# A gated cross-attention and mixture-of-experts block on one core: the way back of the picked rows in exact bf16 parts, another load order, and a last pair in two banks

**Profile.** One profiled execution on the slowest core, in us unless ns is written; L12 is line 12 of the kernel. 1 busy time (PEld: TensorE's weight loads), 2 busy tenths in 40 slices (PEclk: granted clock), 3 DMA queues, 4 the chain that ended last, 5 costly groups with the idle time before them and its releaser, 6 DMA issues.

```text
span 60.2 us, 1231 instructions
## 1 busy us (share of the span) xinstructions
PE 54.4 (90%) x370; PEld 45.6 (76%) x370; DVE 38.9 (65%) x165; ACT 24.3 (40%) x72; POOL 21.8 (36%) x51
## 2 busy tenths in 40 slices
PE   4995999999999999999999999999399999999900
PEld 1363598797989899986799998879187998999600
DVE  0038989999893979222289898736225758777850
ACT  0532738868898242255522222244252402223100
POOL 4404069989929969940020534340000000000000
PEclk9999999999999999999999999999999999999999
DMA  0699991000000000000000001687100000000354
GB/s 0 153 281 263 320 371 61 0 0 0 0 16 0 0 0 0 0 0 5 0 0 0 0 0 40 229 261 208 62 0 0 0 11 0 0 0 0 92 143 120
DMA packets 4695, 3.97 MB, mean 66 GB/s; under 512 B 336, under 2 KB 4560, under 8 KB 4688
## 3 DMA queue, kind: packets, MB, share of 16 engines
q1 hardware_dynamic: 4112, 3.47, 18.3%
q10 hardware_dynamic: 576, 0.41, 2.7%
HBM read 3.36 MB, written 0.52 MB: 65 GB/s over the span
## 4 chain that ended last, share of the span: by engine, by line
PE 53%; DVE 14%; DMA 14%; SPq 10%; issue 4%; ACT 1%; DVEq 0%
PE bank L936 14%; PE bank L937 14%; DMA x_sb<-in_x_dram 8%; PE bank L950 8%; DMA tile_w<-in_routed_w_dram 6%; SPq L307 5%; PE bank L965 4%; PE bank L1028 3%; DVE xn L589 3%; DVE stats L573 2%; PE bank L908 2%; DVE final L752 2%; SPq L301 2%; SPq L310 2%; SPq L300 2%
## 5 line engine op out<-in xcount | busy, mean ns | idle before, releaser
L485 ACT ACTIVATE silu_t<-bank 128x256 f32<-128x256 f32 x24 | 9.2, 385 | 20.2 <-PE bank L937 18.8
L716 DVE TENSOR_TENSOR hid<-silu_t,bank 128x256 f32<-128x256 f32 x24 | 10.0, 419 | 8.7 <-ACT silu_t L485 5.5
L950 PEld LDWEIGHTS bank<-shared_sb,hid 128*128 128x128 f32 x64 | 9.2, 191 | 1.3 <-issue 0.4
L950 PE MATMUL bank<-shared_sb,hid 128*128 128x128 f32 x64 | 10.1, 281 | 0.0
L936 PE MATMUL bank<-x2nT,shared_sb 128*128 128x256 f32 x32 | 9.6, 383 | 0.0
L937 PE MATMUL bank<-x2nT,shared_sb 128*128 128x256 f32 x32 | 9.5, 379 | 0.0
L937 PEld LDWEIGHTS bank<-x2nT,shared_sb 128*128 128x128 f32 x32 | 6.1, 190 | 0.8
L965 PEld LDWEIGHTS bank<-tile_w,hid 128*128 128x128 f32 x32 | 4.5, 191 | 0.6 <-DVE hid L716 0.2
L936 PE MATMUL bank<-x2nT,tile_w 128*128 128x256 f32 x16 | 4.9, 390 | 0.0
L936 PEld LDWEIGHTS bank<-x2nT,shared_sb 128*128 128x128 f32 x32 | 4.8, 191 | 0.1
L367 POOL TENSOR_SCALAR x2g<-x,mean_var,rstd 128x128 f32<-128x128 f32 x6 | 4.7, 799 | 0.3
(11 more groups left out here) (146 smaller groups left out, 98.5 us busy)
## 6 DMA issues: line engine op xcount, KB each, us to landing
tile_w<-in_routed_w_dram SPq DMA_DIRECT2D x6, 192.0 KB, 3.3
shared_sb<-in_shared_w_dram SPq DMA_DIRECT2D x1, 768.0 KB, 6.5
out_dram<-final SPq DMA_DIRECT2D x3, 128.0 KB, 1.9
x_sb<-in_x_dram SPq DMA_DIRECT2D x2, 128.0 KB, 4.0
ctx_sb<-in_ctx_dram SPq DMA_DIRECT2D x2, 128.0 KB, 4.0
x_sb<-in_x_dram SPq DMA_DIRECT2D x1, 256.0 KB, 4.9
ctx_sb<-in_ctx_dram SPq DMA_DIRECT2D x1, 256.0 KB, 5.2
params<-in_attn_params_dram ACTq DMA_DIRECT2D x1, 201.0 KB, 2.8
```

What stands on the lines that cost most here:

```text
L485: nc.scalar.activation(silu_t[:, k % 3, :], bank[UP_BANK[k % 3]][:, 0:256], ACT.Silu).then_inc(silu_ready, 1)
L716: nc.vector.tensor_tensor(hid[:, k % 3, :], silu_t[:, k % 3, :], bank[UP_BANK[k % 3]][:, 256:512], ALU.mult)\
L950: last = nc.tensor.matmul(dst[:, c * P:(c + 1) * P], hid[:, k % 3, i * P:(i + 1) * P], w3s[:, j, :], start=(j == 0 and c == 0), stop=(j == ...
```

**Starting point.**

| what | value |
|---|---|
| time, median of 3 (lowest to highest) | 62.55 us (61.9 to 62.68) |
| the profiled execution: its own time | 61.95 us |
| the profiled execution: its span | 60.2 us |
| TensorE (PE) busy | 54.4 us, 90% of the span |
| VectorE (DVE) busy | 38.9 us, 65% |
| ScalarE (ACT) busy | 24.3 us, 40% |
| GpSimd (POOL) busy | 21.8 us, 36% |
| chain that ended last, by engine | PE 53%; DVE 14%; DMA 14%; SyncE's queue 10% |

**Computes.**

```python
def swiglu(x, w1, w2, w3):
    return silu(x @ w1) * (x @ w2) @ w3

x = x + tanh(g_xattn) * cross_attention(layernorm(x), ctx)      # 8 blocks of 128 x 128
xn = layernorm(x)
shared = swiglu(xn, shared_w1, shared_w2, shared_w3)            # 128 -> 512 -> 128
scores = sigmoid(xn @ router_w)                                 # 16 experts
top = top_k(scores + expert_bias, 2)
gates = sum(one_hot(top) * scores[top])
routed = sum_e swiglu(xn, routed_w1[e], routed_w2[e], routed_w3[e]) * gates[:, e]
out = x + tanh(g_ffn) * (shared + routed)
```

**Modification.**

- The way back of the picked rows. The picked outputs of the four experts lie in 128 rows, 32 for each expert, with zeros where a slot does not belong to the expert. A new fp32 matmul (`sum_picked`) sums the four into 32 rows and writes that sum three times, into 96 rows. From the sum three bf16 parts are made, whose sum is the fp32 number: the first by ScalarE's copy to bf16, the rest by VectorE's subtraction, the second part by GpSimd's copy to bf16, the third by VectorE. `return_picked` is then eight bf16 matmuls of 96 rows deep, where it was eight fp32 matmuls of 128. The turned one-hot is bf16 with 96 rows too. GpSimd makes the summing matrix `slot_sum` early.
- The order of the weight loads: first dense expert, the four picked experts, second dense expert. It was the two dense ones, then the four picked.
- The order of the work on TensorE, VectorE and ScalarE from the first dense chunk on: `pick_up` goes behind the second slot turn, a down- and an up-projection; `return_picked` goes to just ahead of the up-projection of the third chunk of the second dense expert, where it stood ahead of that of the fourth chunk of the first; the sums of both sum banks into `acc` come after all four `add_first`.
- The last chunk goes block by block: the up-projections of its two blocks go to two banks of their own, each with its own silu, product and down-projection. The first of these banks is a sum bank, so it waits for `add_summed(0)`.

```diff
--- before.py
+++ after.py
@@ -39,6 +39,8 @@
     DENSE = TOP
     STRIPS = 4
     SLOTS = 32
+    PARTS = 3
+    ROWS = PARTS * SLOTS
     LISTED = DENSE + STRIPS
     SHARED = G * HJ
     FIRST = SHARED
@@ -52,6 +54,7 @@
     SUM_BANK = (4, 3)
     Y_BANK = (5, 0, 5, 0, 5, 0, 2, 7)
     LAST_BANK = 6
+    LAST_UP_BANK = (1, 4)
     PICK_BANK = 2
     TURN_BANK = (0, 5)
 
@@ -142,7 +145,7 @@
         running = sb("running", [P, B], BF16)
         slot = sb("slot", [P, B])
         slot_hot = sb("slot_hot", [P, B, SLOTS])
-        slot_hot_bf = sb("slot_hot_bf", [P, B, STRIPS, SLOTS], BF16)
+        slot_hot_bf = sb("slot_hot_bf", [P, B, PARTS, SLOTS], BF16)
         key_total = sb("key_total", [P, 8], I32)
         over_part = sb("over_part", [P, 8])
         over_sum = sb("over_sum", [P, 1])
@@ -158,7 +161,11 @@
         pick_hid = sb("pick_hid", [P, P])
         pick_hidT = sb("pick_hidT", [P, P])
         pick_y = sb("pick_y", [P, D])
-        slot_hotT = sb("slot_hotT", [P, B, P])
+        slot_sum = sb("slot_sum", [P, PARTS, SLOTS])
+        y_rest = sb("y_rest", [ROWS, D])
+        y_second = sb("y_second", [ROWS, D], BF16)
+        y_parts = sb("y_parts", [ROWS, D], BF16)
+        slot_hotT = sb("slot_hotT", [ROWS, B, P], BF16)
         unlisted = sb("unlisted", [P, E])
         late = sb("late", [P, B])
         left = sb("left", [P, B, E])
...
@@ -310,7 +324,7 @@
             _, listed = nc.values_load_multi_w_load_instructions(
                 listed_expert[0:1, :], engines=[mybir.EngineType.SP], min_val=0, max_val=E - 1,
                 skip_runtime_bounds_check_because="four bits")
-            for i in range(LISTED):
+            for i in (0, *range(DENSE, LISTED), *range(1, DENSE)):
                 load_expert(i, listed[i])
 
             for g in range(G - 1):
@@ -398,6 +412,8 @@
                 pool.wait_ge(pick_consts_ready, 2 + i)
                 pool.tensor_tensor(slot_ident[:, :], slot_ident[:, :], ident[:, i * SLOTS:(i + 1) * SLOTS], ALU.add)\
                     .then_inc(pick_consts_ready, 1)
+            pool.wait_ge(pick_consts_ready, 2 + STRIPS)
+            pool.tensor_copy(slot_sum[:, :, :], slot_ident[:, None, :].to_broadcast([P, PARTS, SLOTS])).then_inc(slot_sum_ready, 1)
             pool.memset(over_weight[:, 0:DENSE], -1.0).then_inc(pick_consts_ready, 1)
             pool.memset(over_weight[:, DENSE:8], 0.0).then_inc(pick_consts_ready, 1)
             pool.wait_ge(pick_consts_ready, 4 + STRIPS)
@@ -428,7 +444,9 @@
             pool.wait_ge(slot_hot_ready, 1)
             for t in range(2):
                 pool.tensor_copy(slot_hot_bf[:, 4 * t:4 * t + 4, :, :],
-                                 slot_hot[:, 4 * t:4 * t + 4, None, :].to_broadcast([P, 4, STRIPS, SLOTS])).then_inc(slot_hot_bf_ready, 1)
+                                 slot_hot[:, 4 * t:4 * t + 4, None, :].to_broadcast([P, 4, PARTS, SLOTS])).then_inc(slot_hot_bf_ready, 1)
+            pool.wait_ge(y_rest_ready, 1)
+            pool.tensor_copy(y_parts[SLOTS:2 * SLOTS, :], y_rest[SLOTS:2 * SLOTS, :]).then_inc(y_middle_ready, 1)
 
         @block.scalar
         def _(act):
@@ -531,21 +549,29 @@
                 silu(k)
             def copy_slots(t):
                 act.wait_ge(slot_hot_turned, t + 1)
-                nc.scalar.copy(slot_hotT[:, 4 * t:4 * t + 4, :].rearrange("p b s -> p (b s)"), bank[TURN_BANK[t]][:, :])\
+                nc.scalar.copy(slot_hotT[:, 4 * t:4 * t + 4, :].rearrange("p b s -> p (b s)"), bank[TURN_BANK[t]][0:ROWS, :])\
                     .then_inc(slot_hotT_ready, 1)
 
             act.wait_ge(picked_done, 1)
             nc.scalar.copy(picked[:, :], pick_bank[:, 0:D + E]).then_inc(picked_ready, 1)
             copy_slots(0)
             silu(FIRST)
+            copy_slots(1)
+            silu(FIRST + 1)
             act.wait_ge(pick_up_done, 1)
             nc.scalar.activation(pick_silu[:, :], pick_bank[:, 0:P], ACT.Silu).then_inc(pick_silu_ready, 1)
-            copy_slots(1)
-            silu(FIRST + 1)
+            silu(FIRST + 2)
             act.wait_ge(pick_y_done, 1)
             nc.scalar.copy(pick_y[:, :], pick_bank[:, 0:D]).then_inc(pick_y_ready, 1)
-            for k in range(FIRST + 2, CHUNKS):
+            silu(FIRST + 3)
+            act.wait_ge(y_summed, 1)
+            nc.scalar.copy(y_parts[:, :], pick_bank[0:ROWS, 0:D]).then_inc(y_first_ready, 1)
+            for k in range(SECOND, CHUNKS - 1):
                 silu(k)
+            for i in range(2):
+                act.wait_ge(up_done, CHUNKS + i)
+                act.wait_ge(hid_ready, CHUNKS - 3)
+                nc.scalar.activation(silu_t[:, (CHUNKS - 1) % 3, i * P:(i + 1) * P], bank[LAST_UP_BANK[i]][:, 0:P], ACT.Silu).then_inc(silu_ready, 1)
 
             act.wait_ge(final_ready[G - 1], 1)
             act.dma_start(o_dram[:, B - 1, :], final[:, B - 1, :]).then_inc(stored, 16)
@@ -705,6 +731,16 @@
                 dve.wait_ge(pick_hid_turned, 1)
                 nc.vector.tensor_copy(pick_hidT[:, :], pick_bank[:, 0:P]).then_inc(pick_hidT_ready, 1)
 
+            def part_picked():
+
+                dve.wait_ge(y_first_ready, 1)
+                nc.vector.tensor_tensor(y_rest[:, :], pick_bank[0:ROWS, 0:D], y_parts[:, :], ALU.subtract).then_inc(y_rest_ready, 1)
+                dve.wait_ge(y_rest_ready, 1)
+                nc.vector.tensor_copy(y_second[2 * SLOTS:ROWS, :], y_rest[2 * SLOTS:ROWS, :]).then_inc(y_second_ready, 1)
+                dve.wait_ge(y_second_ready, 1)
+                nc.vector.tensor_tensor(y_parts[2 * SLOTS:ROWS, :], y_rest[2 * SLOTS:ROWS, :], y_second[2 * SLOTS:ROWS, :], ALU.subtract)\
+                    .then_inc(y_last_ready, 1)
+
             def gate_dense():
                 dve.wait_ge(dense_part_ready, DENSE)
                 step(nc.vector.reduce_sum(dense_gate[:, :], dense_part[:, :, :, :].rearrange("p i b e -> p (i b) e"), AX))
@@ -716,32 +752,31 @@
                 nc.vector.tensor_tensor(hid[:, k % 3, :], silu_t[:, k % 3, :], bank[UP_BANK[k % 3]][:, 256:512], ALU.mult)\
                     .then_inc(hid_ready, 1)
 
+            def share_last():
+                for i in range(2):
+                    dve.wait_ge(silu_ready, CHUNKS + i)
+                    dve.wait_ge(down_done, CHUNKS - 3)
+                    nc.vector.tensor_tensor(hid[:, (CHUNKS - 1) % 3, i * P:(i + 1) * P], silu_t[:, (CHUNKS - 1) % 3, i * P:(i + 1) * P],
+                                            bank[LAST_UP_BANK[i]][:, P:2 * P], ALU.mult).then_inc(hid_ready, 1)
+
             def add_first(g):
                 k = FIRST + g
                 dve.wait_ge(down_done, k + 1)
-                if g >= 2:
-                    dve.wait_ge(sum_added, 2)
                 for i in range(2):
                     b = 2 * g + i
-                    base = x2 if g < 2 else acc
-                    nc.vector.scalar_tensor_tensor(acc[:, b, :], bank[Y_BANK[k - FIRST]][:, i * D:(i + 1) * D], dense_gate[:, b:b + 1], base[:, b, :],
+                    nc.vector.scalar_tensor_tensor(acc[:, b, :], bank[Y_BANK[k - FIRST]][:, i * D:(i + 1) * D], dense_gate[:, b:b + 1], x2[:, b, :],
                                                    ALU.mult, ALU.add).then_inc(acc_ready, 1)
 
             def add_summed(t):
 
                 dve.wait_ge(pick_returned, 1)
-                if t == 0:
-                    dve.wait_ge(acc_ready, 4)
-                base = (acc, x2)[t]
+                dve.wait_ge(acc_ready, 4 * (t + 1))
                 nc.vector.scalar_tensor_tensor(acc[:, 4 * t:4 * t + 4, :].rearrange("p b d -> p (b d)"), bank[SUM_BANK[t]][:, :], tanh_g[:, 1:2],
-                                               base[:, 4 * t:4 * t + 4, :].rearrange("p b d -> p (b d)"), ALU.mult, ALU.add).then_inc(sum_added, 1)
+                                               acc[:, 4 * t:4 * t + 4, :].rearrange("p b d -> p (b d)"), ALU.mult, ALU.add).then_inc(sum_added, 1)
 
             def add_second(g):
                 k = SECOND + g
-                if g < 2:
-                    dve.wait_ge(sum_added, 1)
-                else:
-                    dve.wait_ge(acc_ready, 2 * (g + 1))
+                dve.wait_ge(sum_added, g // 2 + 1)
                 for i in range(2):
                     b = 2 * g + i
                     if b == B - 2:
@@ -816,23 +851,24 @@
             spread_picked()
             join_picked()
             share(FIRST)
+            count_pairs()
+            share(FIRST + 1)
             hide_picked()
+            add_first(0)
             copy_pick_hid()
-            share(FIRST + 1)
-            count_pairs()
-            add_first(0)
             share(FIRST + 2)
             add_first(1)
+            share(FIRST + 3)
+            part_picked()
+            add_first(2)
+            share(SECOND)
+            add_first(3)
+            share(SECOND + 1)
             add_summed(0)
             add_summed(1)
-            share(FIRST + 3)
-            share(SECOND)
-            add_first(2)
-            share(SECOND + 1)
```

(58 more changed lines are left out.)

**Effect.** New time over old: 0.957, so faster.

| | before | after |
|---|---|---|
| median (lowest to highest) | 62.61 us (61.9 to 62.87) | 59.7 us (59.55 to 59.73) |
| ratio, 95% interval | | 0.957 [0.948, 0.965] |
| profiled execution: own time, span | 61.95 us, 60.2 us | 59.55 us, 57.8 us |

The kernel became 4.3% faster; 60.4 us was forecast, in a range from 59.5 to 61.5.

The account below looks back on a forecast made before the run. TensorE was to gain about 2.0 us (0.98 wait, about 1.25 way back, less 0.22 sum), but VectorE's queue to set the end near 55.8 us against 57.97: 62.55 - 2.1 = 60.4 us, range 59.5 to 61.5.

Parts of the forecast that it names:

- The wait for the last picked weights: On TensorE before pick_up: earlier load and about 1.5 us of work ahead fill the idle time, 0.98 us off.
- The way back in bf16: On TensorE: eight bf16 matmuls cost 0.45 to 0.6 us instead of 1.79, about 1.25 us off.
- the added sum: On TensorE by the down-projections: sum_picked, one fp32 matmul, adds 0.22 us.
- The steps that make the three bf16 parts: On ScalarE, VectorE and GpSimd: copy, subtract, cast finish before the way back, behind some 2.5 us of TensorE's other work.
- VectorE, not TensorE, was said to set the end: In the tail: about 5 us of VectorE work from the way back near 50.7 us sets the end near 55.8 us.
- The last pair block by block: Last chunk in halves: replaces a silu and a 0.42 us product in series, mostly hidden behind VectorE's queue.
- the forecast's two sums: TensorE reaches the end about 2.0 us earlier; VectorE's end moves from 57.97 to near 55.8 us, 2.1 us off expected.

**Why the prediction was right, and which step of it missed.**

The main cause: from the first dense chunk to its last up-projection TensorE had no idle time but one wait for weights, and the change took away that wait (0.98 us in the profile before) and three quarters of the way back of the picked rows (1.79 us before, 0.45 after). In the profiles TensorE's last up-projection starts 12.88 us after the matmul that gathers the picked rows, where it was 14.86 us: 1.98 us less, with about 2.0 forecast. The last six output sums start 2.12 us earlier by the same count, with 2.1 forecast.

- The wait for the last picked weights was said to go in full. It went. What removes it is the order of work, that is, the up-projection of the picked rows (`pick_up`) behind a slot turn and two more projections. The load order is not needed for it: with the old load order and the new order of work the kernel took 59.7 us, as the changed kernel did, and showed no wait. With `pick_up` back in its old place and the old load order the wait was 1.77 us and the kernel took 61.18 us; with the new load order and the old place it was none in one execution and 0.97 us in another.
- The way back in bf16 was said to save 1.25 us and to cost 0.22 for the added sum. Eight matmuls take 0.45 us where they took 1.79, a quarter. The Trainium skill says in "FP8 and Floating Point Precision", section "TensorE Precision Notes", that a true fp32 matmul makes four passes through the array; the trace agrees, 1.79 / 0.45 = 4.0. With the fp32 way back put into the new order the last sums started 0.95 us later, where 1.34 - 0.22 = 1.12 of TensorE's time was at stake.
- The steps that make the three bf16 parts were said to hide behind some 2.5 us of TensorE's other work. They did: TensorE had 2.6 us of it, the last part was ready at 49.40 us and the way back began at 50.44. That is owed to the place alone. With the way back three chunk steps earlier TensorE waited 1.08 us for the parts and 0.38 us for a bank sum, and the kernel took 61.45 us: the gain was gone but for 0.5 us.
- VectorE, not TensorE, was said to set the end. This step missed. VectorE is indeed busy without a gap from its last wait at 51 us on, and it ends at 55.61 us, with 55.8 forecast. But leaving out 0.7 us of its work between the way back and the end moved the last sums by 0.00 us: it then waited for the silu of the last pair. In the changed kernel that silu ends at 53.73 us and VectorE starts the product behind it at 53.77, so TensorE's chain of work with the silu behind it and VectorE's queue come out level. The time came out as forecast all the same, since the forecast's two sums, 2.0 us on TensorE and 2.1 at the end, lay so close together: naming the wrong queue cost nothing, and that is luck. No run shortened TensorE's chain alone, so whether VectorE would then hold the end is not shown.
- The last pair block by block was said to be mostly hidden. With the last pair whole again the last sums started 0.10 us later.

Wait, way back and last pair make 0.98 + 0.95 + 0.10 = 2.03 of the 2.12 us; the remaining 0.09 us was not isolated.

The median fell by 2.9 us, 0.8 more than forecast. The two profiled executions differ by 2.4 us in their own times (61.95 - 59.55), of which 0.24 us is an earlier start of the gather. A part of the 0.8 lies in the starting point: the forecast took 2.1 us, read from an execution of 61.95 us, off a median of 62.55; taken off that execution it gives 59.85 us. In four sets of executions the kernel before had medians between 61.95 and 62.61 us. Two causes of this spread are open. The wait for the weights was sized by one execution at 0.98 us, and with both of its remedies undone another execution had 1.77 us of it, so some executions of before may have waited longer than the profiled one. Or they came to the changed part late: the kernel with the last pair whole has no such wait and still spread from 59.8 to 61.81 us, and one execution told below came to the gather 1.52 us late. The other executions of the kernel before have no trace, so neither is shown.

**What to carry to other kernels.**

A wait for a load on the engine that sets the pace can be filled by work that needs nothing from the load; once that work covered the wait here, the order of the loads did not matter any more. Splitting an fp32 operand into exact bf16 parts made a matmul with an exact one-hot four times shorter here, but a chain of small steps on other engines comes with it (1.6 us here, from the end of the sum at 47.8 to 49.4), and the gain is there only where the matmul stands late enough to cover that chain. A queue without gaps is not proof of what sets the end: take some of its work away and see whether the end moves.

**What the runs showed of the hardware that was not expected.**

Issuing the six weight loads is uneven. The rows of the loads in the kernel after, all loads of that tile (shortest, median and longest issue in ns, first and last start in us):

```profile
L321 SPq DMA_DIRECT2D tile_w<-in_routed_w_dram x6: 332/333/1777, 36.1 to 40.1; - x6
```

One of the six takes 1.78 us where the others take about 0.33; in the kernel before it was 1.24 us. In nine of the ten profiles the longest issue took 1.2 to 1.9 us, and it was not always the same of the six. In the tenth, with the new load order and `pick_up` in its old place, no issue was long, all six were out in 3.0 us, and TensorE had no wait. What makes an issue long stays open.

That same execution came to the gather 1.52 us late. Its TensorE rows from 5 to 9.7 us follow on each other at up to twice the distance of the kernel after. Here are the same two transposes and the row behind them, first of the kernel after and then of that execution:

```profile
7.43 0.38 PE L908 MATMUL bank<-ident,ctx_sb 128*128 128x128 f32 x2
7.65 0.66 PE L931 MATMUL bank<-h,xnT 128*128 128x128 f32 x4
```

```profile
8.40 0.63 PE L908 MATMUL bank<-ident,ctx_sb 128*128 128x128 f32 x2
8.83 1.06 PE L931 MATMUL bank<-h,xnT 128*128 128x128 f32 x4
```

The second pair ends its issue after 0.43 us (8.40 to 8.83), where it takes 0.22 us in the kernel after (7.43 to 7.65). That is what the lower of the two clock levels (1.2 of 2.4 GHz) would give, though the granted clock of these stretches is recorded as 1.00, so it is a reading and not shown. The Trainium skill warns in "TensorE: Matmul & The Clock Gate", section "Seeing it yourself", that the clock gate's events in a trace are not to be trusted in full; the rows here fit that. The row that follows these (L924) starts at 9.69 where it starts at 8.15 in the kernel after, 1.54 us later, so all of the delay has arisen by then. A comparison from one row behind the start to another, as in the table of the result, is free of it.
